# A two-layer attention and mixture-of-experts kernel on 8 cores: a new order of work on every engine, and idle products on TensorE

## The chip, the cores and the metric

The kernel runs on the 8 cores of one Trainium2 chip. The cores share nothing: each takes 2 of 16 sequences of 256 tokens (128 features) and its own copy of all weights. The time is device microseconds (us) of the slowest core.

## What is computed

Layer 0 is an attention of 16 heads (8 wide) with relative positions, and a feed-forward block with 8 experts. Layer 1 is an attention without positions, and a block that has an attention of its own and again 8 experts. Cut to what matters:

```python
# layer 0: attention with relative positions, clipped to -64..8
q, k, v = proj(Wq, bq), proj(Wk, bk), proj(Wv, bv)
attn = einsum('bhld,bhrd->bhlr', q, k) * scale
rel  = einsum('bhld,lrd->bhlr', q, dist_emb[clip(r - l, -64, 8) + 64]) * scale
out  = softmax(attn + rel) @ v;  out = out @ Wo.T + bo
# layer 0: feed-forward: x = x + n + (n @ mix_w + mix_b), then top 2 of 8 experts
h = silu(einsum('td,edf->tef', n, w1) + b1)
y = einsum('tef,efd->ted', h, w2) + b2;  out = einsum('te,ted->td', combine, y)
# layer 1: a plain attention; beside it a block with its own attention, experts with gelu, layer norms
```

## The kernel before

**Tiling.** A core has B = 2 sequences of T = 2 tiles of 128 tokens. There are six attentions: 0 and 1 are those of layer 0, with relative positions, 2 to 5 those of layer 1 (two for each sequence). An attention is cut into 4 slots, a slot into 2 units. For attentions 0 and 1 the unit k takes `scores.2k` and `scores.2k+1` on TensorE (one for each 128 keys), `partial_max` on VectorE, `turn_max` on TensorE, `minus_max` on VectorE, `shift` on GpSimd, `subtract` on TensorE, `exp` on ScalarE. Two units make a slot: `values`, `take_values` (ScalarE), `turn_values`, `divide` (VectorE). Units alternate between two score banks of PSUM. Before an attention 0 or 1 has scores, its queries are spread: eight expansions in two groups of four (`spread.0` to `spread.3` for the first half of the heads, `spread.4` to `spread.7` for the second), each followed by `mask_spread` on VectorE, and `mask` on GpSimd copies the queries by head.

**Attentions 2 to 5** take `qk` (both projections, TensorE), `high` (ScalarE), `low` (VectorE), then on SyncE `put` (a store to DRAM) and `copies` (six loads back, spread over the partitions). Then come eight `most` products (a first pass that gives each row's maximum, read by `take_most`), `maxima`, and eight `score` products that `exp` reads.

**Experts.** Each of 4 mixtures (f = 0 to 3) has 16 `up` products, numbered through as `up.0` to `up.63`, and 16 `down`. An `up` waits until the activation of the one before has freed `up_bank`; `hidden` on ScalarE reads it (with `tanh` there and `silu` on VectorE in layer 0, with the gelu table in layer 1).

**What sets the order.** Each engine has a handwritten string of words in `ORDER`, which it works through in order; semaphores between the engines are set by what the words need. An engine that waits holds up every word behind it. One PSUM bank, `small`, is shared by many products on TensorE (`turn_x`, `turn_hid`, `v`, `q` and `k` of attention 1, `qk`, `mix`, `logits`, half of the first four expansions and all later ones): each of them waits until VectorE or ScalarE has read the one before. `down_bank` is shared by `turn_max`, `turn_values`, half of the `down` products and the other half of the first four expansions; `free_down_bank` waits for their readers.

**Names and lines.** `turn` is L839, `by_token` L847 (`v`, `mix`, `logits`, `o`), `project` L855, `spread_queries` L871, `scores` L902 to L915, `turn_max` L949, `subtract` L956, `turn_values` L994, `project_both` L1002 (`qk`), `most` L1016, `score` L1030, `up` L1064, `down` L1083. On VectorE `mask_spread` is L1244, `low_parts` L1259 (`q_low`, `k_low`), `partial_max` L1270, `minus_max` L1283, `low` L1326 and L1330. On ScalarE `exp` is L592, `hidden` of layer 1 L569, the table load L579. On GpSimd `mask` is L740, `place_values` L770, `root` L714. A helper `fill` is there, but no word of `ORDER` calls it.

Of the kernel before, what the change touches and what calls it, by code (L numbers as in the profile page):

```python
# [13 lines left out]
P = 128  # L14
# [77 lines left out]
        down.6 spread.10 scores.12 turn_max.5 scores.13 turn_gates.0 up.10 subtract.5 turn_max.6 b2.0 up.11 scores.14
        scores.15 up.12 spread.11 subtract.6 turn_max.7 down.7 down.8 down.9 values.2 spread.12 scores.16 spread.13
        subtract.7 scores.17 turn_values.2 down.10 spread.14 down.11 turn_max.8 scores.18 values.3 spread.15 subtract.8
        scores.19 turn_values.3 turn_n1.1 up.13 scores.20 up.14 turn_max.9 turn_ao.0 scores.21 mix.1 down.12 down.13
        subtract.9 o.0 turn_max.10 up.15 values.4 scores.22 subtract.10 scores.23 down.14 down.15 turn_hid.1 turn_max.11
        scores.24 logits.1 scores.25 subtract.11 up.16 turn_x.2 turn_values.4 scores.26 turn_max.12 up.17 scores.27 qk.2
        subtract.12 up.18 turn_max.13 values.5 scores.28 scores.29 v.2 turn_values.5 subtract.13 v.3 up.19 values.6
        turn_max.14 scores.30 scores.31 turn_gates.1 up.20 b2.1 subtract.14 turn_max.15 up.21 turn_values.6 qk.3 most.0
        subtract.15 up.22 down.16 most.1 values.7 most.2 most.3 down.17 down.18 most.4 up.23 turn_values.7 down.19  # L100
        most.5 most.6 turn_ao.1 up.24 down.20 down.21 up.25 most.7 o.1 up.26 down.22 most.8 most.9 up.27 turn_most.2
        down.23 down.24 down.25 most.10 most.11 up.28 down.26 most.12 down.27 score.0 up.29 score.1 most.13 up.30
        most.14 most.15 values.8 up.31 down.28 score.2 score.3 down.29 down.30 turn_most.3 down.31 score.4 score.5
        turn_values.8 values.9 score.6 score.7 values.10 turn_x.3 turn_values.9 score.8 score.9 qk.4 turn_values.10
        values.11 score.10 score.11 turn_values.11 values.12 turn_ao.2 score.12 score.13 o.2 turn_values.12 values.13
        qk.5 values.14 score.14 score.15 turn_values.13 turn_hid.2 turn_values.14 logits.2 up.32 values.15 most.16
        most.17 v.4 up.33 most.18 turn_values.15 most.19 up.34 turn_ao.3 up.35 most.20 most.21 o.3 up.36 down.32
        turn_gates.2 up.37 down.33 most.22 most.23 up.38 b2.2 down.34 most.24 most.25 up.39 down.35 most.26 up.40
        most.27 turn_most.4 down.36 up.41 most.28 most.29 down.37 up.42 down.38 most.30 most.31 up.43 down.39 down.40
        score.16 score.17 down.41 down.42 down.43 turn_most.5 score.18 score.19 values.16 v.5 score.20 score.21  # L110
        values.17 turn_values.16 score.22 score.23 turn_values.17 values.18 score.24 score.25 turn_values.18 values.19
# [95 lines left out]
def build(nc, a, out):  # L207
# [4 lines left out]
    with ctx:  # L212
# [613 lines left out]
        def _(pe):  # L826
# [241 lines left out]
            def down(i):  # L1068
# [523 lines left out]
```

## Time and profile before

| | us |
|---|---|
| median of 3 runs | 284.73 |
| lowest, highest | 284.15, 285.58 |
| the profiled execution | 284.13 |
| its span on the slowest core (core 0) | 282.3 |
| spans of cores 1 to 7 | 278.3 to 281.5 |

Busy shares of core 0 are 90% for TensorE (253.6 us), 68% for VectorE, 56% for ScalarE and 22% for GpSimd. The span runs from the first to the last instruction of a core; 1.8 us of the profiled execution lie outside it. A share of busy time is an average over stages: a matmul at half the clock counts as busy for twice as long, so the clock column of the windows has to be read beside it.

### The profile page before, as it was taken

To read this page: it belongs to the slowest core of one execution; us is meant where nothing else is said; L and a number is where in the kernel's file an instruction comes from. 1 tells how busy PE (TensorE), PEld (TensorE's weight loads), DVE (VectorE), ACT (ScalarE), POOL (GpSimd) and SP (SyncE) were. 2 spreads that over 40 slices of the span, in tenths; PEclk is the share of its full clock that TensorE was granted. 3 is DMA by queue.
4 is the path that set the end of the run, shared out by engine and by line. 5 is a ranking of instruction groups with operands and counts; after the bars stand their busy time and mean duration, and the time that the engine had idled before them with its cause. 6 is when DMAs were issued, how large, how long until landed. Compare 5 with 4: busy or idle time off the path is not lost.

```text
span 282.3 us, 6203 instructions; the slowest of 8 cores (278.3 to 282.3 us)
## 1 busy us (share of the span) xinstructions
PE 253.6 (90%) x2344; PEld 214.0 (76%) x2344; DVE 192.9 (68%) x474; ACT 158.1 (56%) x309; POOL 61.2 (22%) x70
## 2 busy tenths in 40 slices
PE   0849599899999999999999999879999999999991
PEld 0639478689799978877888777556878767899891
DVE  3688879878787888989899863684688314434324
ACT  2500356673543554668364889782435799992350
POOL 6682323112362553241000020400000003000000
PEclk9977799999999999999999999985999999999998
DMA  6999990000000000131300001540000000000000
GB/s 150 265 308 226 296 277 19 3 0 2 2 2 0 2 0 2 77 113 63 117 11 19 2 19 77 183 120 0 1 20 1 21 2 2 0 2 19 3 0 19
DMA packets 13516, 17.27 MB, mean 61 GB/s; under 512 B 2016, under 2 KB 8560, under 8 KB 13488
## 3 DMA queue, kind: packets, MB, share of 16 engines
q1 hardware_dynamic: 12688, 16.50, 20.0%
q10 hardware_dynamic: 800, 0.39, 0.6%
q8 instruction: 19, 0.31, 0.4%
q14 instruction: 9, 0.07, 0.1%
HBM read 14.00 MB, written 2.36 MB: 58 GB/s over the span
## 4 chain that ended last, share of the span: by engine, by line
PE 70%; DVE 15%; ACT 6%; issue 5%; POOL 1%; DMA 1%; DVEq 1%; ACTq 0%; POOLq 0%
PE up_bank L1064 14%; PE value_bank L1083 9%; PE down_bank L1083 9%; PE score L1064 6%; PE score L915 5%; PE small L847 4%; PE score L1016 3%; PE value_bank L982 3%; PE score L902 2%; PE score L956 2%; PE value_bank L975 2%; DVE hT L1389 2%; PE score L1030 2%; PE small L839 2%; DVE pm L1270 2%
## 5 line engine op out<-in xcount | busy, mean ns | idle before, releaser
L592 ACT ACTIVATE probs<-score 128x1024 f32<-128x1024 f32 x48 | 47.6, 1024 | 12.1 <-PE score L956 8.7
L1064 PE MATMUL up_bank<-hidT,w 128*128 128x256 f32 x176 | 50.1, 409 | 2.4 <-ACT hT L569 2.0
L1310 DVE TENSOR_REDUCE most<-score 128x4 f32<-128x1024 f32 x32 | 38.1, 1221 | 4.0 <-PE score L1016 2.7
L714 POOL TENSOR_TENSOR rstd<-ve,half 128x2 f32<-128x2 f32 x12 | 8.5, 710 | 148.0 <-DVE ve L1210 147.9
L567 ACT ACTIVATE half_up<-up_bank,half_b 128x256 f32<-128x256 f32 x64 | 26.8, 472 | 22.0 <-PE up_bank L1064 21.8
L1064 PEld LDWEIGHTS up_bank<-hidT,w 128*128 128x128 f32 x176 | 31.7, 199 | 8.7 <-ACT hT L569 2.8
L1083 PE MATMUL value_bank<-w,hT 128*128 128x128 f32 x256 | 33.1, 276 | 1.2 <-DVE hT L1389 1.2
L1083 PE MATMUL down_bank<-w,hT 128*128 128x128 f32 x256 | 33.3, 279 | 0.0
L1083 PEld LDWEIGHTS value_bank<-w,hT 128*128 128x128 f32 x256 | 31.2, 192 | 2.4 <-DVE hT L1389 1.6
L1083 PEld LDWEIGHTS down_bank<-w,hT 128*128 128x128 f32 x256 | 31.7, 195 | 1.5 <-issue 0.4
L1389 DVE SCALAR_TENSOR_TENSOR hT<-tanh_up,half_up 128x512 f32<-128x512 f32 x32 | 26.1, 822 | 4.2 <-ACT tanh_up L575 3.0
L750 POOL TENSOR_TENSOR shift<-nm,const 16x512 fp32r<-16x512 f32 x16 | 17.0, 1061 | 48.3 <-DVE nm L1283 48.1
L1270 DVE TRANSPOSE_TENSOR_REDUCE pm<-score 128x16 f32<-128x512 f32 x32 | 22.6, 710 | 3.3 <-PE score L915 2.0
L915 PE MATMUL score<-qx,toep 128*128 128x128 f32 x168 | 23.9, 285 | 0.0
L915 PEld LDWEIGHTS score<-qx,toep 128*128 128x128 f32 x168 | 22.1, 202 | 0.0
L575 ACT ACTIVATE tanh_up<-half_up 128x512 f32<-128x512 f32 x32 | 20.2, 631 | 1.0
L569 ACT ACTIVATE hT<-score,b 128x256 f32<-128x256 f32 x40 | 15.7, 479 | 7.0 <-PE score L1064 6.8
L569 ACT ACTIVATE hT<-up_bank,b 128x256 f32<-128x256 f32 x24 | 10.0, 468 | 17.1 <-PE up_bank L1064 17.1
L1064 PE MATMUL score<-hidT,w 128*128 128x256 f32 x80 | 18.9, 382 | 0.0
L740 POOL TENSOR_TENSOR qm<-qs,const 128x1024 fp32r<-128x1024 f32 x8 | 15.6, 1947 | 11.3 <-PE score L915 11.0
L982 PE MATMUL value_bank<-probs,vz 128*32 128x128 f32 x512 | 17.3, 275 | 0.4 <-DVEq L1413 0.3
L902 PE MATMUL score<-qm,ks 128*128 128x256 f32 x64 | 16.5, 342 | 0.0
(170 smaller groups left out, 396.5 us busy)
## 6 DMA issues: line engine op xcount, KB each, us to landing
w<-in_L_ffn_w SPq DMA_DIRECT2D x2, 1024.0 KB, 10.7
w<-in_L_ffn_We SPq DMA_DIRECT2D x2, 1024.0 KB, 10.5
by_head<-halves SPq DMA_DIRECT2D x4, 512.0 KB, 3.4
ks<-by_head SPq DMA_DIRECT2D x12, 128.0 KB, 3.1
qs<-by_head SPq DMA_DIRECT2D x12, 128.0 KB, 2.9
qs<-mostT SPq DMA_DIRECT2D x4, 128.0 KB, 2.6
rows<-in_rows SPq DMA_DIRECT2D x1, 448.0 KB, 4.4
rows<-in_rows SPq DMA_DIRECT2D x1, 320.0 KB, 5.3
```

Of the source, the lines that this page charges most:

```text
L567: last = act.activation(half_up[:, i % 2, ft % 2, :], src, ACT.Identity, scale=0.5, bias=half_b1[:, at])
L569: last = act.activation(hT[:, e % HIDDEN, ft, :], src, ACT.Gelu, bias=b1[:, 1, at])
L575: act.activation(tanh_up[:, i % 2, :, :], half_up[:, i % 2, :, :], ACT.Tanh).then_inc(tanh_done.sem, 1)
L592: act.activation(probs[:, x % KEPT, :], src[:, :], ACT.Exp, scale=SCALE).then_inc(probs_ready.sem, 1)
L902: last = pe.matmul(view[:, group * GH:(group + 1) * GH, :], ks[:, att % 2, PAIR * heads + group, kb * P:(kb + 1) * P], qm[:, s % 2, group, ...
L915: last = pe.matmul(view[:, :, m * RHO:(m + 1) * RHO], toep[:, at:at + P], qx[:, s // T % 2, :, l0:l0 + RHO], start=False, stop=True, skip_ ...
L982: last = pe.matmul(values_out[GD * n:GD * (n + 1), 0:P], vz[:, att % 2, kb, u, PAIR * (z % G) + e, :], p[:, at:at + P], start=u == kb == 0 ...
L1064: last = pe.matmul(hidden_bank(i)[:, (ft % 2) * L:(ft % 2 + 1) * L], w1[:, layer_of(f), e, ft * P:(ft + 1) * P], hidT[:, f % B, :], start= ...
L1083: last = pe.matmul(down_out[place][:, t * D:(t + 1) * D], hT[:, e % HIDDEN, ft, t * P:(t + 1) * P], w2[:, layer_of(f), e, ft, :], start=ft ...
L1270: last = v.tensor_reduce(pm[:, k % 2, kb * 16:(kb + 1) * 16], score_of(("scores", k))[:, kb * UH * U:(kb + 1) * UH * U].rearrange("p (b c) ...
L1310: v.tensor_reduce(most[:, att % 2, :, PAIR * jp:PAIR * jp + PAIR, g].rearrange("p t e -> p e t"), score_of(("most", m)).rearrange("p (e t ...
L1389: v.scalar_tensor_tensor(hT[:, e % HIDDEN, 2 * pair:2 * pair + 2, :], tanh_up[:, i % 2, :, :], 1.0, half_up[:, i % 2, :, :], ALU.add, ALU. ...
```

## The change

All four strings of `ORDER` are rewritten (`sync` stays), `fill` now multiplies 512 columns in place of 128, and 12 words `fill.N` stand in the string of TensorE. Those before `scores.3` write a half of a score bank which nobody has filled yet; those later write the last quarter of `down_bank`, after `free_down_bank`.

```diff
     "tensor": """
-        turn_x.0 q.0 k.0 turn_n1.0 k.1 q.1 spread.0 spread.1 mix.0 spread.2 spread.3 v.0 scores.0 scores.1
+        fill.10 turn_x.0 fill.2 q.0 v.0 k.0 turn_n1.0 k.1 q.1 spread.0 spread.1 fill.3 spread.2 fill.1 spread.3 fill.1
+        mix.0 fill.2 scores.0 scores.1 spread.4 scores.2 scores.3 turn_max.0 spread.5 turn_max.1 spread.6 subtract.0
...
@@
-                    pe.matmul(bank, ones[:, :], ones[:, :], start=True, stop=True)
+                    pe.matmul(bank, ones[:, :], shift[:, 1, :, :].rearrange("p a b -> p (a b)"), start=True, stop=True)
@@
             pe.wait_ge(ones_ready, 1)
+            pe.wait_ge(shift_ready, 1)
...
                     if ("scores", 3) not in begun:
-                        fill(i, score[1][:, 512:512 + P])
+                        fill(i, score[1][:, 512:1024])
+                    elif ("up", 0) not in begun:
+                        pe.wait_ge(k_split.sem, k_split.at(0, 2))
+                        fill(i, up_bank[:, :])
                     else:
-                        pe.wait_ge(k_split.sem, k_split.at(0, 2))
-                        fill(i, up_bank[:, 0:P])
+                        free_down_bank()
+                        for _ in range(i):
+                            pe.matmul(down_bank[:, 3 * P:], eye, eye, start=True, stop=True)
```

On VectorE the four `mask_spread` of the first half now stand together ahead of `add_mix.0`, `take_v.0` stands ahead of `q_low.0`, and `q_low.2` and `q_low.3` come after the first six units' maxima have begun. On GpSimd `root.1` and `far` come ahead of `spread_copy`, `place` (L770) comes ahead of `mask.0`, and `mask.2` ahead of `shift.0`. On ScalarE `high.4` moves from between `exp.25` and `take_values.11` to between `exp.28` and `exp.29`, on VectorE `low.4` from before `divide.11` to behind `norm_x1.2`, and `low.5` from behind `norm_x1.2` to behind `take_most.16`.

Three places on TensorE. The first is the start: `turn_x.0`, the projections `q.0` (L855 into score), `k.0`, `k.1`, `q.1`, and the first expansions. Before:

```order
L839 MATMUL small<-eye,xn 128x128 x2
L855 MATMUL score<-xT,wq 128x256 x2
L855 MATMUL score<-xT,wk 128x256 x2
L839 MATMUL small<-eye,n 128x128 x2
L855 MATMUL up_bank<-xT,wk 128x256 x2
L855 MATMUL value_bank<-xT,wq 128x256 x2
L871 MATMUL small<-qs,spread 128x256 x2
L871 MATMUL down_bank<-qs,spread 128x256 x2
L847 MATMUL small<-mixw,n1T 128x128 x2
L871 MATMUL small<-qs,spread 128x256 x2
L871 MATMUL down_bank<-qs,spread 128x256 x2
L847 MATMUL small<-wv,xT 128x128 x2
```

And now, where L945 are the idle products, from the first of them to the second pair of expansions:

```order
L945 MATMUL score<-shift,ones 128x512 x10
L840 MATMUL small<-eye,xn 128x128 x2
L945 MATMUL score<-shift,ones 128x512 x2
L856 MATMUL score<-xT,wq 128x256 x2
L848 MATMUL small<-wv,xT 128x128 x2
L856 MATMUL score<-xT,wk 128x256 x2
L840 MATMUL small<-eye,n 128x128 x2
...
L872 MATMUL down_bank<-qs,spread 128x256 x2
L945 MATMUL score<-shift,ones 128x512 x3
L872 MATMUL small<-qs,spread 128x256 x2
L945 MATMUL score<-shift,ones 128x512
L872 MATMUL down_bank<-qs,spread 128x256 x2
```

The value projection `v.0` (`small<-wv,xT`) went from the end to behind `q.0`, the mix product behind all four expansions, and idle products stand in between.

The second place is TensorE between the first two `subtract` (L956) and the first `up`. Before, from `turn_max.0`:

```order
L949 MATMUL down_bank<-eye,pm 16x128
L902 MATMUL score<-qm,ks 128x256 x2
L909 MATMUL score<-qm,far_keys 128x4x48 x2
L915 MATMUL score<-qx,toep 128x8x16
L855 MATMUL small<-xT,wq 128x256 x2
L956 MATMUL score<-shift,ones 128x512 x2
L855 MATMUL small<-xT,wq 128x256 x2
L902 MATMUL score<-qm,ks 128x256 x2
L915 MATMUL score<-qx,toep 128x8x16 x4
L949 MATMUL down_bank<-eye,pm 16x128
```

And now, from `turn_max.0`:

```order
L950 MATMUL down_bank<-eye,pm 16x128
L872 MATMUL small<-qs,spread 128x256 x2
L950 MATMUL down_bank<-eye,pm 16x128
L872 MATMUL small<-qs,spread 128x256 x2
L957 MATMUL score<-shift,ones 128x512 x4
L872 MATMUL small<-qs,spread 128x256 x2
L903 MATMUL score<-qm,ks 128x256 x2
```

The projections `q.2` and `q.3` of attention 1 (`small<-xT,wq`) no longer stand around `subtract.0`; expansions of attention 0 stand there, and `subtract.1` follows `subtract.0` at once.

The third place is TensorE around the first `most` of attention 4 (L1016) and `up.34`. Before, from `up.32`:

```order
L1064 MATMUL up_bank<-hidT,w 128x256 x2
L982 MATMUL value_bank<-probs,vz 32x128 x16
L1016 MATMUL score<-ks,qs 128x256 x8
L847 MATMUL small<-wv,xT 128x128 x2
L1064 MATMUL up_bank<-hidT,w 128x256 x2
L1016 MATMUL score<-ks,qs 128x256 x4
L994 MATMUL down_bank<-eye,pv 128x128
L1016 MATMUL score<-ks,qs 128x256 x4
L1064 MATMUL up_bank<-hidT,w 128x256 x2
```

And now, from `up.32`:

```order
L1065 MATMUL up_bank<-hidT,w 128x256 x2
L848 MATMUL small<-wv,xT 128x128 x2
L983 MATMUL value_bank<-probs,vz 32x128 x16
L1102 MATMUL down_bank<-eye 128x128 x4
L1065 MATMUL up_bank<-hidT,w 128x256 x2
L995 MATMUL down_bank<-eye,pv 128x128
L1003 MATMUL small<-xT,wqk 128x256 x2
L1102 MATMUL down_bank<-eye 128x128 x5
L1017 MATMUL score<-ks,qs 128x256 x8
L1065 MATMUL up_bank<-hidT,w 128x256 x2
```

`most.16` (x8 is two words, of 4 matmuls each) went from ahead of `up.33` to behind it, with `qk.5` and nine idle products between `values.15` and it.

## Rows read from the trace of the kernel before

**Rows 1.** Spans of the cores, with the mean granted clock of TensorE.

```profile
core 0: 282.3 us, clock 0.961
core 5: 281.5 us, clock 0.968
```

**Rows 2.** Windows: length, busy us of each engine (instructions), granted clock, DMA share, GB/s.

```profile
17.90:24.60 6.70, 5.58 (x26) 5.32 (x26) 5.57 (x13) 0.10 (x1) 2.80 (x4) 0.50 1.07 320
31.70:34.60 2.90, 2.77 (x9) 2.44 (x10) 2.64 (x10) 0.68 (x2) 0.69 (x1) 0.50 1.03 299
188.70:198.30 9.60, 8.59 (x29) 6.31 (x30) 5.58 (x12) 3.12 (x11) 0.00 (x0) 0.50 0.12 36
...
8.00:11.40 3.40, 3.40 (x10) 2.73 (x11) 2.09 (x5) 0.84 (x3) 2.12 (x4) 1.00 0.97 221
42.00:186.00 144.00, 139.88 (x1411) 118.19 (x1410) 117.50 (x262) 89.33 (x168) 35.76 (x32) 1.00 0.11 36
```

**Rows 3.** TensorE's timeline at the start: start, us, instruction, [idle before, releaser].

```profile
7.88 2.05 PE L855 MATMUL score<-xT,wq 128*128 128x256 f32 x4 [0.56 <-ACT xT L521]
...
12.28 1.03 PE L855 MATMUL value_bank<-xT,wq 128*128 128x256 f32 x4
...
16.20 0.68 PE L847 MATMUL small<-mixw,n1T 128*128 128x128 f32 x4 [2.43 <-DVEq L1194]
...
20.70 0.77 PE L902 MATMUL score<-qm,ks 128*128 128x256 f32 x2
...
28.02 0.73 PE L956 MATMUL score<-shift,ones 128*128 128x512 f32 x2
31.83 2.05 PE L855 MATMUL small<-xT,wq 128*128 128x256 f32 x4 [3.08 <-DVEq L1194]
...
35.69 1.05 PE L915 MATMUL score<-qx,toep 128*128 128x128 f32 x8
...
38.76 1.11 PE L1064 MATMUL up_bank<-hidT,w 128*128 128x256 f32 x4
...
42.11 1.08 PE L975 MATMUL value_bank<-probs,vp 128*32 128x128 f32 x32
```

**Rows 4.** VectorE's timeline at the start, same columns.

```profile
14.10 1.18 DVE L1210 TENSOR_SCALAR ve<-mv 128x2 f32<-128x2 f32 x1
...
19.80 0.69 DVE L1244 TENSOR_TENSOR qx<-down_bank,const 128x512 f32<-128x512 f32 x1
```

**Rows 5.** ScalarE's timeline at the start: the first two `exp`.

```profile
29.05 1.02 ACT L592 ACTIVATE probs<-score 128x1024 f32<-128x1024 f32 x1
...
38.24 1.02 ACT L592 ACTIVATE probs<-score 128x1024 f32<-128x1024 f32 x1
```

**Rows 6.** GpSimd's timeline at the start.

```profile
13.36 3.86 POOL L740 TENSOR_TENSOR qm<-qs,const 128x1024 fp32r<-128x1024 f32 x2
...
18.65 1.80 POOL L770 MEMSET vz<- 128x2048 f32 x1
```

**Rows 7.** Landing of the value weights of attention 0 on core 1: last figure, us from issue.

```profile
wv<-in_L_attn_Wv ACTq DMA_DIRECT2D x1, 64.0 KB, 9.2
```

**Rows 8.** TensorE's timeline late: the first `most` and `up.34`.

```profile
183.97 0.51 PE L1016 MATMUL score<-ks,qs 32*128 32x256 f32 x8
...
189.21 2.07 PE L1064 MATMUL up_bank<-hidT,w 128*128 128x256 f32 x4 [1.48 <-ACT hT L569]
```

**Rows 9.** VectorE late: `low.5`.

```profile
179.20 0.87 DVE L1330 SCALAR_TENSOR_TENSOR halves<-small,cols,halves 128x256 fp32r<-128x256 f32 x2
```

**Rows 10.** SyncE late: `put.4` and `copies.4`; last the page's row on copies, us to landing.

```profile
173.30 0.33 SPq L475 DMA_DIRECT2D by_head<-halves  x1
176.04 2.80 SPq L484 DMA_DIRECT2D ks<-by_head  x3
178.89 1.90 SPq L484 DMA_DIRECT2D qs<-by_head  x3
...
qs<-by_head SPq DMA_DIRECT2D x12, 128.0 KB, 2.9
```

More of the change, by code:

```diff
@@ L92 @@
[L92 to L111, printed above, removed]
@@ new lines @@
+        mix.0 fill.2 scores.0 scores.1 spread.4 scores.2 scores.3 turn_max.0 spread.5 turn_max.1 spread.6 subtract.0
+        subtract.1 spread.7 scores.4 scores.5 turn_x.1 scores.6 scores.7 turn_hid.0 values.0 k.2 turn_max.2 up.0
+        turn_values.0 up.1 subtract.2 logits.0 up.2 turn_max.3 scores.8 v.1 up.3 subtract.3 scores.9 up.4 turn_n1.1
+        values.1 turn_max.4 up.5 mix.1 scores.10 down.0 q.2 subtract.4 scores.11 down.1 down.2 up.6 turn_max.5 scores.12
+        up.7 scores.13 turn_hid.1 down.3 q.3 down.4 down.5 down.6 down.7 turn_max.6 spread.8 up.8 subtract.5 spread.9
@@ new lines @@
+        subtract.12 turn_max.13 up.17 logits.1 values.4 up.18 subtract.13 scores.28 turn_x.2 turn_values.4 scores.29
+        qk.2 up.19 scores.30 scores.31 up.20 turn_max.14 qk.3 values.5 up.21 turn_max.15 values.6 subtract.14
+        turn_values.5 up.22 v.2 turn_values.6 subtract.15 up.23 v.3 most.0 most.1 values.7 down.16 down.17 most.2 most.3
+        turn_gates.1 up.24 down.18 down.19 most.4 most.5 up.25 down.20 down.21 up.26 most.6 most.7 down.22 down.23
+        down.24 most.8 down.25 most.9 turn_most.2 up.27 most.10 b2.1 up.28 most.11 score.0 up.29 down.26 most.12 most.13
@@ new lines @@
+        up.30 turn_values.7 down.27 score.1 up.31 most.14 most.15 values.8 turn_ao.1 down.28 down.29 o.1 score.2 score.3
+        down.30 turn_most.3 down.31 score.4 score.5 turn_values.8 values.9 score.6 score.7 values.10 turn_x.3
+        turn_values.9 score.8 score.9 values.11 v.4 turn_values.10 fill.2 turn_values.11 values.12 turn_ao.2 score.10
+        score.11 turn_values.12 o.2 fill.1 score.12 qk.4 score.13 values.13 score.14 score.15 turn_hid.2 values.14
+        turn_values.13 logits.2 turn_values.14 up.32 v.5 values.15 fill.4 up.33 turn_values.15 qk.5 fill.5 most.16
@@ L138 @@
+        take_values.22 take_hid.3 hidden.44 hidden.45 hidden.46 hidden.47 hidden.48 hidden.49 router_exp.3 hidden.50
+        top_exp.3 hidden.51 hidden.52 take_values.23 hidden.53 hidden.54 hidden.55 hidden.56 take_gates.3 hidden.57
+        hidden.58 hidden.59 hidden.60 hidden.61 hidden.62 hidden.63 take_ao.5
     """,
     "vector": """
[L140 to L141 removed]
@@ L162 @@
-        take_most.31 add.19 split_most.5 add.20 add.21 take_v.5 divide.16 divide.17 divide.18 divide.19 add_o.4
-        divide.20 var_x1.3 norm_x1.3 divide.21 take_logits.3 router.3 add.22 compare.3 choose.3 add.23 var_acc.2
-        norm_acc.2 add.24 add.25 add.26 add.27 divide.22 add.28 add.29 divide.23 add.30 add_b2.3 add.31 var_acc.3
+        var_x.0 norm_x.0 var_n1.0 norm_n1.0 bias0.0 take_v.0 q_low.0 k_low.0 var_x.1 mask_spread.0 mask_spread.1
+        mask_spread.2 mask_spread.3 add_mix.0 q_low.1 partial_max.0 partial_max.1 mask_spread.4 partial_max.2
```

110 lines of the change are left out of this document (57 added, 53 removed).

## The prediction

> **What bounds the kernel now.** I read the cores first, then the windows, then each engine's timeline where the windows show a loss. The slowest core is core 0 with 282.3 us, the next is core 5 with 281.5 [rows 1]. From 42 to 186 us TensorE is busy for 139.88 of 144.00 us, all of it at the full clock [rows 2]: there it is the bound, and an edit can win at most the 4.1 us of idle time. So whatever is won before 42 us is kept, provided that TensorE then has its work ready. Three stretches stand at a granted clock of 0.50, that is 1.2 GHz: 17.9 to 24.6, 31.7 to 34.6 and 188.7 to 198.3, with 5.58, 2.77 and 8.59 us of TensorE work; half of each sum, 2.8, 1.4 and 4.3 us, is what the clock costs [rows 2]. Each follows a hole: 2.43 us before the mix product at 16.20, 3.08 us before `q.3` at 31.83, 1.48 us before `up.34` at 189.21 [rows 3, 8]. A fourth loss hides behind a granted clock of 1.00: `q.0` takes 2.05 us at 7.88, where the same four records of `q.1` take 1.03 at 12.28 [rows 2, 3]. The span holds 253.6 us of TensorE work, so with 6.7 us before its first product and some 6 after its last, the losses are in the start and around 189.
>
> **The start, part by part.** The ten idle products of `fill.10` can run from 1.9 us (when GpSimd has cleared `shift`) to the first transpose at 6.7. Two `subtract` matmuls of the same size take 0.73 us with their pipeline [rows 3], so ten take 2.5 to 4.5 us at the two clocks and are out of the way. They warm the engine: `q.0` and `k.0` fall by 1.0 and 0.7 us. The granted clock's row taken alone says 1.00 there, and by it this gain would be nothing; I go by the durations. The Trainium skill (TensorE: Matmul & The Clock Gate, What's actually happening) says that the default state is the throttled one and that activity releases it. By that page the gain is real, and by the clock column it is nil; the trace's 2.05 against 1.03 agrees with the page.
>
> The gain does not go straight to the end of the start, as VectorE is the limit there: `take_v.0` (about 0.5) now stands ahead of `q_low.0`, and the bias sums before it end at 11.2. What does move it is VectorE's order. Before, `add_mix.0` and `k_low.1` stood between the second and the third `mask_spread`, and the last ended at 19.80 + 0.69 = 20.5; `scores.0` began at 20.70 [rows 3, 4]. Walking the new queue with these durations (`q_low.0` from 11.7, `k_low.0`, `var_x.1`, then four `mask_spread` of 0.69 from 15.5, since the last small operation of `var_x.1` took 1.18 us while GpSimd worked [rows 4] and GpSimd works there still; each is held a little by its expansion), the last ends at 18.7 and `scores.0` begins at 18.9: 1.8 us earlier. On GpSimd `place` (1.80 and two small ones) is now ahead of `mask.0` (half of 3.86) [rows 6]: that mask ends near 17.9, one us inside the cover of the expansions; were the cover gone, it would cost its excess only.
>
> The fills between the expansions, 3, 1, 1 and 2, cost 0.2 us each at the full clock, 1.5 in all, in gaps that sum to 2.9. They can keep the clock up, so the first four `scores`, 20.70 to 26.9 before with `v.0`, `turn_x.1` and `v.1` between, take 3.4 us of work at the full clock (eight records of 128 columns take 1.05 [rows 3]), 18.9 to 22.8 with one expansion. Then the largest step: `subtract.0` came at 28.02 and `exp.0` at 29.05, but `exp.1` only at 38.24, since `q.3`, `scores.4` and `scores.5` stood ahead of `subtract.1` and `q.3` waited 3.08 us for VectorE [rows 3, 5]. Now `subtract.1` follows at once, and no product of attention 1 waits there. `shift.0` waits for `mask.2` (1.9, from 22.8), so `subtract.0` comes at 25.8, `subtract.1` at 26.9. From 27.3: one expansion 0.4, `scores.4` to `scores.7` 3.8, `turn_x.1` and `turn_hid.0` 0.5, `values.0` 1.0 (1.08 with its pipeline [rows 3]), `k.2` 0.9 and `turn_max.2` 0.2 give `up.0` at 34.1, against 38.76 [rows 3]: 4.7 us earlier.
>
> By then more is done: four expansions (1.7), two `scores` (1.5), `values.0` (1.0) and `k.2` (0.9), 5.2 with rounding, less `v.1`, `q.2`, `q.3` and `logits.0`, 2.5: a surplus of 2.7 us. Work done early is worth its time only if nothing runs short; VectorE, busy for 117.50 of 144 [rows 2], has by the same count a surplus of 0.4. I take half, 1.3. The start gives 4.7 + 1.3 = **6.0 us**, with 4.0 (no surplus, some clock lost) and 7.4 as ends.
>
> **42 to 186.** Everything is reordered, but the same work is there and 4.1 us of idle time was all there was to win. New waits cost, shorter ones gain: 0, from +1.5 to -1.
>
> **Around 189.** `low.4` now stands where `low.5` stood, behind `norm_x1.2`, so it ends near 179.7 (`low.5` ended at 179.20 + 0.87 [rows 9]); all times here are those of before, without the start's gain. The chain from there is in the rows of attention 4: `put.4` at 173.30, first copy issued at 176.04, so 2.7; issues of 2.80 and 1.90, the last copy landing 2.9 after the last issue began [rows 10]: 179.8 + 2.7 + 4.1 + 2.9 = 189.5. The first `most` stood at 183.97 [rows 8] and now waits till 189.5, with `up.34` behind it at 190.0 in place of 189.21. That is +0.8. Three table loads on ScalarE held `up.34` before and hold it still, so its own wait would last till 189.2 in any case; `v.5` (0.6) moved forward and `most.18` and `most.19` (0.5) moved back cancel. `low.5`, behind `take_most.16`, ends near 192; the same chain lands `copies.5` at 202, where TensorE has work until about 200.5 before `most.24`: between 0 and 1.5, I take +0.7. Together **+1.5 us**, from 0.5 to 2.5.
>
> The nine idle products there (0.22 each, 2.0 in all) lie inside the hole. They may keep the clock from falling at 188.7, worth up to 4.3 us on core 0; but the other cores are close behind: with core 0 mended alone, the slowest is core 5, 0.8 us better [rows 1, 2]. The `most` still waits for 1.3 us behind them. I take **-1.5**, with 0 and -4.3 as ends.
>
> **The sum.** 282.3 - 6.0 + 0 + 1.5 - 1.5 = 276.3 us. With the 1.8 outside the span the profiled execution would be 278.1, and as the median of before lies 0.6 above its profiled execution, the median is **278.7 us**.
>
> **Rivals.**
> *All holes closed.* The late stretch is gone on all cores (-2.8 more) and the whole surplus is kept (-1.4): 274.5. For it: the slots of the idle products are at the holes. Against it: the wait for `copies.4` is outside their reach. Chance 0.15.
> *The idle products do not hold the clock.* VectorE is then still the limit of the start, but the first scores run at 1.2 GHz: of the 6.0 the clock's 2.8 + 1.4, a part of it in waits anyway, so 3.0, is lost, and the late credit of 1.5: 283.2. For it: between 23 and 27 us the walk leaves waits of 0.4 to 1.2 us on TensorE with no idle product in them, and holes came before each slow stretch. Chance 0.17.
> *The odd cores gain less.* On core 1 the value weights land 9.2 us after their issue at 2.8, at 12.0 [rows 7], and `v.0` now stands ahead of `k.0`; TensorE sits from 8.9 to 12.0. Before, those cores were held there too, by `root.1` behind the late `spread`. With the wait 1.5 us longer than on core 0's walk, the slowest core is at 280.2 in the measured time. Chance 0.13.
> *Slower than before.* One mechanism, the copies behind `low.4`: if they land 2 us later than 189.5, TensorE idles over 3 us, the clock falls as it did after 3.08 us at 31.83 [rows 3], a stretch like the 9.60 us costs 4.3 on cores that had none, and attention 5 repeats the wait (2 us). It decides from 6.0 us in all; 0.8 + 2 + 4.3 + 2 = 9.1, less 6.0 is +3.1, without the -1.5: 287.8. Against it: the landings of both copies before agree within a few tenths. Chance 0.07.
>
> **Chances and range.** My forecast has 0.48. A measurement tells half a per cent, so the bounds are 283.3 and 286.2. Faster: 0.48 + 0.15 + 0.13 and half of the second rival, 0.84 in all; same 0.10; slower 0.06. The range takes in the ends of the start (4.0 to 7.4) and of the clock term: 274.5 to 283.3.
>
> **What would show it.** `scores.0` near 19 and `up.0` near 34; a granted clock of 1.00 from 14 to 28; `exp.1` next to `exp.0`; no more than 5 us of idle time on TensorE in the 144 us that follow; `most.16` waiting for a copy that lands ten us behind `low.4`, with `up.34` behind it. Wrong would be the prediction where `up.0` is on time but TensorE's idle time in the middle grows by the same amount, since VectorE could not follow; or where a slow stretch appears after 23 us.

## The result and the profile after

| | before | after |
|---|---|---|
| median, us (runs) | 284.56 (4) | 282.02 (4) |
| lowest, highest | 284.15, 285.58 | 280.57, 282.46 |
| the profiled execution | 284.13 | 282.46 |

The ratio of after to before is 0.987, with a 95% interval of 0.983 to 0.992: 0.8 to 1.7% faster, 2.5 us by the medians. A second set of runs of the same kernel (the last experiment) gave 281.94 us and 0.989 (0.985 to 0.994). The prediction said 278.7 us: faster, and inside its range, but the gain is less than half of the 6.0 us that it promised. Single executions of several kernels (one of 28 of before, 316.51 us) had the four cores of one die at a mean clock of 0.80 to 0.89 and took some 30 us longer; the ratios leave out such executions.

The cores of after, spans and granted clock, against [rows 1]; the slowest is another core now:

```profile
core 0: 279.2 us, clock 0.986
...
core 4: 276.3 us, clock 0.982
core 5: 280.7 us, clock 0.984
```

The windows of core 0. The first three rows are the three slow stretches of [rows 2], the next two are where the clock is low now, then come the first projections, the middle, and the stretch around 189:

```profile
17.90:24.60 6.70, 6.63 (x39) 6.14 (x40) 5.09 (x10) 0.00 (x0) 3.56 (x4) 0.75 0.98 265
31.70:34.60 2.90, 2.90 (x24) 2.90 (x23) 2.68 (x8) 0.20 (x1) 0.42 (x1) 0.84 0.63 116
188.70:198.30 9.60, 9.60 (x75) 8.05 (x75) 8.71 (x11) 2.90 (x7) 0.00 (x0) 1.00 0.30 102
19.00:22.80 3.80, 3.80 (x20) 3.61 (x19) 2.37 (x6) 0.00 (x0) 2.54 (x3) 0.55 0.92 281
29.40:32.50 3.10, 3.10 (x12) 2.66 (x13) 2.66 (x9) 1.72 (x2) 0.69 (x1) 0.50 0.79 182
...
42.00:186.00 144.00, 139.97 (x1381) 119.04 (x1381) 113.47 (x272) 90.44 (x174) 35.07 (x31) 1.00 0.14 43
```

The middle is as full as before (4.03 us idle against 4.12), the late stretch at 1.2 GHz is gone on this core, and the start has two stretches at 1.2 GHz as it had before. The first is about 3.4 us long (0.55 is the mean over a window of 3.80, part of it at 1.00) instead of 6.7, the second at least 3.1 instead of 2.9. TensorE's timeline of core 0 at the start, against [rows 3]:

```profile
2.01 4.08 PE L945 MATMUL score<-shift,ones 128*128 128x512 f32 x10 [2.01 <-POOL shift L698]
...
7.74 1.10 PE L856 MATMUL score<-xT,wq 128*128 128x256 f32 x4
10.20 0.71 PE L848 MATMUL small<-wv,xT 128*128 128x128 f32 x4 [1.35 <-DMA wv<-in_L_attn_Wv]
...
17.06 0.47 PE L872 MATMUL small<-qs,spread 128*128 128x256 f32 x2 [2.02 <-DVEq L1200]
...
20.12 0.63 PE L903 MATMUL score<-qm,ks 128*128 128x256 f32 x2
20.55 1.91 PE L916 MATMUL score<-qx,toep 128*128 128x128 f32 x8
...
27.25 0.27 PE L950 MATMUL down_bank<-eye,pm 128*16 128x128 f32 x1 [1.89 <-DVE pm L1283]
...
28.33 0.70 PE L957 MATMUL score<-shift,ones 128*128 128x512 f32 x2
29.37 1.22 PE L957 MATMUL score<-shift,ones 128*128 128x512 f32 x2 [0.33 <-POOL shift L751]
...
38.21 1.03 PE L1065 MATMUL up_bank<-hidT,w 128*128 128x256 f32 x4
```

`q.0` takes 1.10 us where it took 2.05: the cold start is gone. `v.0` (L848) waits 1.35 us for its weight. The engine then waits 2.02 us ahead of the third expansion, and eight `scores` records take 1.91 us (1.05 at the full clock), since the clock has fallen all the same. VectorE, GpSimd and ScalarE on the same core, against [rows 4 to 6]; each fence is the timeline of one engine:

```profile
14.51 1.62 DVE L1216 TENSOR_SCALAR ve<-mv 128x2 f32<-128x2 f32 x1
16.16 0.69 DVE L1250 TENSOR_TENSOR qx<-small,const 128x512 f32<-128x512 f32 x1
...
31.12 0.17 DVE L1216 TENSOR_SCALAR ve<-mv 128x2 f32<-128x2 f32 x1
```

```profile
14.30 1.81 POOL L771 MEMSET vz<- 128x2048 f32 x1
...
16.61 3.87 POOL L741 TENSOR_TENSOR qm<-qs,const 128x1024 fp32r<-128x1024 f32 x2
...
25.18 1.89 POOL L741 TENSOR_TENSOR qm<-qs,const 128x1024 fp32r<-128x1024 f32 x1 [3.47 <-PE score L916]
27.15 2.16 POOL L751 TENSOR_TENSOR shift<-nm,const 16x512 fp32r<-16x512 f32 x2
```

```profile
29.07 1.02 ACT L593 ACTIVATE probs<-score 128x1024 f32<-128x1024 f32 x1 [14.28 <-PE score L957]
30.62 1.02 ACT L593 ACTIVATE probs<-score 128x1024 f32<-128x1024 f32 x1 [0.53 <-PE score L957]
```

The memset of `place` holds the last small operation of `var_x.1` (two elements a partition) for 1.62 us, which takes 0.17 with GpSimd idle. `shift.0` stands behind `mask.2`, which may not begin before the `scores` that read its buffer are done. So `exp.0` comes no earlier than before, while `exp.1` comes 7.6 us earlier. On core 5, the slowest, `v.0` waits 3.43 us and the clock is down at once:

```profile
7.67 1.10 PE L856 MATMUL score<-xT,wq 128*128 128x256 f32 x4
12.21 1.05 PE L848 MATMUL small<-wv,xT 128*128 128x128 f32 x4 [3.43 <-DMA wv<-in_L_attn_Wv]
13.05 1.91 PE L856 MATMUL score<-xT,wk 128*128 128x256 f32 x4
```

Late, core 0, TensorE, against [rows 8]:

```profile
186.03 1.33 PE L1102 MATMUL down_bank<-eye 128*128 128x128 f32 x10
188.54 0.52 PE L1017 MATMUL score<-ks,qs 32*128 32x256 f32 x8 [1.19 <-DMA qs<-by_head]
188.99 1.13 PE L1065 MATMUL up_bank<-hidT,w 128*128 128x256 f32 x4
```

**All eight cores.** Core 0 misleads as a yardstick: before, its first `up` (38.76) was among the earliest, and the others' stood at up to 41.54. The table has medians over the eight cores, from TensorE's timelines: the start of `up.0`, of the first `most` (L1017 here), of the first `up` that is written to a score bank, and the end of the last product.

| us | `up.0` | first `most` | `up` into score | end |
|---|---|---|---|---|
| before | 39.84 | 130.10 | 235.53 | 275.17 |
| after | 37.01 | 128.10 | 232.97 | 272.39 |
| after, second set | 36.41 | 127.57 | 233.69 | 273.12 |

The start gives 2.8 to 3.4 us, and 2.0 to 2.8 of it is left at the first `most` and at the end. One core of one execution can mislead: in the second set core 0 has its `up.0` at 36.22, 2.5 us before its start in the kernel before, where the first set has 38.21.

### The profile page after: what moved, and what is told of

Its sections match the earlier page's. It is cut to its first block, busy times and chain, and to the rows that moved or that the text cites. A ratio compares the mean times of both kernels' runs of the same rounds, so it can differ in the third digit from the quotient of the medians.

```text
span 280.7 us, 6295 instructions; the slowest of 8 cores (276.3 to 280.7 us)
## 1 busy us (share of the span) xinstructions
PE 257.7 (92%) x2387; PEld 216.9 (77%) x2387; DVE 189.9 (68%) x474; ACT 157.8 (56%) x309; POOL 62.2 (22%) x70
## 4 chain that ended last, share of the span: by engine, by line
PE 73%; DVE 10%; DMA 6%; ACT 4%; issue 3%; SPq 1%; POOL 1%; ACTq 1%; DVEq 0%; POOLq 0%
PE up_bank L1065 13%; PE down_bank L1084 10%; PE value_bank L1084 9%; PE score L1065 6%; PE score L916 5%; PE value_bank L983 4%; DMA wv<-in_L_attn_Wv 3%; PE small L848 3%; PE score L1017 3%; PE score L957 3%; PE value_bank L976 3%; PE score L1031 2%; PE score L903 2%; DVE pm L1276 2%; PE small L840 2%
## 5 line engine op out<-in xcount | busy, mean ns | idle before, releaser
L1065 PE MATMUL up_bank<-hidT,w 128*128 128x256 f32 x176 | 46.9, 389 | 0.8 <-ACT half_up L568 0.4
L1065 PEld LDWEIGHTS up_bank<-hidT,w 128*128 128x128 f32 x176 | 30.2, 190 | 6.3 <-ACT half_up L568 1.8
L1084 PEld LDWEIGHTS down_bank<-w,hT 128*128 128x128 f32 x256 | 31.1, 192 | 1.5 <-issue 0.2
L1395 DVE SCALAR_TENSOR_TENSOR hT<-tanh_up,half_up 128x512 f32<-128x512 f32 x32 | 22.4, 705 | 3.7 <-ACT tanh_up L576 2.9
L916 PE MATMUL score<-qx,toep 128*128 128x128 f32 x168 | 22.7, 275 | 0.0
L916 PEld LDWEIGHTS score<-qx,toep 128*128 128x128 f32 x168 | 20.8, 191 | 0.0
L1065 PEld LDWEIGHTS score<-hidT,w 128*128 128x128 f32 x80 | 14.5, 191 | 1.8 <-issue 0.2
## 6 DMA issues: line engine op xcount, KB each, us to landing
w<-in_L_ffn_w SPq DMA_DIRECT2D x2, 1024.0 KB, 11.5
```

Source lines behind the costliest of these rows:

```text
L916: last = pe.matmul(view[:, :, m * RHO:(m + 1) * RHO], toep[:, at:at + P], qx[:, s // T % 2, :, l0:l0 + RHO], start=False, stop=True, skip_ ...
L1065: last = pe.matmul(hidden_bank(i)[:, (ft % 2) * L:(ft % 2 + 1) * L], w1[:, layer_of(f), e, ft * P:(ft + 1) * P], hidT[:, f % B, :], start= ...
L1084: last = pe.matmul(down_out[place][:, t * D:(t + 1) * D], hT[:, e % HIDDEN, ft, t * P:(t + 1) * P], w2[:, layer_of(f), e, ft, :], start=ft ...
L1395: v.scalar_tensor_tensor(hT[:, e % HIDDEN, 2 * pair:2 * pair + 2, :], tanh_up[:, i % 2, :, :], 1.0, half_up[:, i % 2, :, :], ALU.add, ALU. ...
```

## The experiments

Each time is a median, and each ratio is to the kernel before, run beside it.

### Which part of the order

The queues of all engines can be cut at one place near 168 us (behind `score.9`, `exp.24`, `divide.10`, `clear.5`), where old and new order have done the same words. `e1_first_part` is the new order up to the cut and the old one behind it; `e2_second_part` is the reverse.

```diff
 # e1_first_part, against after
-    "tensor": new up to score.9, new behind it
+    "tensor": new up to score.9, old behind it
 # e2_second_part, against after
-    "tensor": new up to score.9, new behind it
+    "tensor": old up to score.9, new behind it
```

> The changed queues up to the two products of attention 3's ninth score (about 168 us), from there on the queues of before; the idle products of the start stay. Theory A (the start and the second part both bring something): 2 us under before, 0.6 to 1 us over the changed kernel, since the third transpose of x stood 1.8 us earlier on core 0 in the changed trace. Theory B (the whole gain is in the second part, where the slow stretch at 189 us is gone): within 0.5 us of before.

> The queues of before up to about 168 us, and from there the changed ones with their 12 idle products. Theory A: 1 us under before. Theory B: 2.5 to 3.5 us under before, as much as the changed kernel.

Measured: `e1_first_part` 282.87 us, ratio 0.990 (0.985 to 0.994); `e2_second_part` 285.21 us, ratio 1.001 (0.998 to 1.003). The gain is in the part before 168 us; the later move of `low.4`, `qk.4` and the late idle products bring nothing by themselves that these intervals could tell.

### Order or clock

`e3_no_idle` is the changed kernel without any `fill`. `e4_old_order_idle` is the old order with idle products in its holes.

```diff
 # e4_old_order_idle, "tensor", old order
+fill.10 turn_x.0 fill.2 ... +fill.10 mix.0 ... +fill.3 spread.2 ... +fill.4 v.0 ... +fill.13 q.3
+... fill.10 up.34
```

> The changed kernel without any idle product, order unchanged. If the idle products hold the clock: cold first projections again (1.7 us of TensorE work, hidden in part), a slow stretch after the hole at 15 to 17 us and one after 187 us; 1.5 to 4 us over the changed kernel. If the clock falls anyway where it matters, or lies hidden behind VectorE: within 0.5 us of it.

> The queues of before with idle products alone: 10 ahead of the first transpose, 2 behind it, 10 ahead of the mix product, 3 and 4 around the next pair of expansions, 13 ahead of q.3, 10 small ones ahead of up.34. If the clock is what the old order loses (2.8 + 1.4 + 4.3 us in the three slow stretches of core 0): 2 to 5 us under before. If VectorE hides it: within 1 us of before.

Measured: `e3_no_idle` 283.34 us, ratio 0.993 (0.990 to 0.996); `e4_old_order_idle` 285.88 us, ratio 1.002 (0.999 to 1.006). Read alone, these say that the order is worth about 2 us and the clock nothing outside the new order. The medians over the cores say more:

| us | `up.0` | first `most` | `up` into score | end |
|---|---|---|---|---|
| before | 39.84 | 130.10 | 235.53 | 275.17 |
| `e3_no_idle` | 38.03 | 129.42 | 233.90 | 273.34 |
| `e4_old_order_idle` | 38.18 | 128.45 | 236.93 | 276.55 |
| `e1_first_part` | 36.72 | 127.84 | 232.18 | 271.79 |
| `e2_second_part` | 40.05 | 130.31 | 237.52 | 276.96 |

Either measure alone wins 1.7 to 1.8 us at `up.0`, both together 2.8 to 3.1. In `e4_old_order_idle` the whole start of core 0 has the full clock, and its first `most` is 1.65 us early by the medians; that kernel loses it, and 1.4 us more, late. TensorE's timeline of its core 6 shows where:

```profile
187.16 0.81 PE L1019 MATMUL score<-ks,qs 32*128 32x256 f32 x8 [3.76 <-DMA qs<-by_head]
187.90 1.22 PE L850 MATMUL small<-wv,xT 128*128 128x128 f32 x4
...
192.61 4.43 PE L1104 MATMUL down_bank<-eye 128*128 128x128 f32 x20
196.88 1.03 PE L1067 MATMUL up_bank<-hidT,w 128*128 128x256 f32 x4
```

The first `most` waits 3.76 us for its copies and the clock falls. The ten idle products (20 records) now take 4.43 us right ahead of `up.34`, where at the full clock they would take at most 2.7 (ten such records take 1.33 in after): work that was meant to hold the clock is in the way once it has fallen. The window of core 0 of the same kernel has no clock loss at the start:

```profile
0.00:42.00 42.00, 33.54 (x170) 26.34 (x171) 29.18 (x81) 12.86 (x26) 21.91 (x33) 1.00 0.83 214
```

and yet its `up.0` is at 39.06, against 38.76 before. One core of one execution says little here: its landings differ from those of the trace before, and only the medians over the cores show the 1.7 us.

### The wait of `v.0`, and GpSimd's order

```diff
 # e5_v0_late, "tensor"
-fill.2 q.0 v.0 k.0 ... spread.0 spread.1 fill.3 spread.2
+fill.2 q.0 k.0 ... spread.0 spread.1 v.0 fill.3 spread.2
 # "vector": take_v.0 from ahead of q_low.0 to behind mask_spread.1
 # e6_gpsimd, "gpsimd"
-gain_n1.0 place.0 mask.0 mask.1 half_b1.0 root.2 mask.2 shift.0 shift.1
+gain_n1.0 mask.0 mask.1 place.0 half_b1.0 root.2 shift.0 mask.2 shift.1
 # e8_both_more_idle: both edits, and on "tensor"
-fill.3 spread.2 ... scores.3 turn_max.0 spread.5 turn_max.1
+fill.4 spread.2 ... scores.3 fill.6 turn_max.0 spread.5 fill.6 turn_max.1
```

> The changed kernel with v.0 alone taken back from its new place: on TensorE it stands behind spread.1 (was: between q.0 and k.0), its addition take_v.0 on VectorE behind mask_spread.1 (was: ahead of q_low.0). In the changed kernel v.0 waited 1.35 us for the weight wv on core 0 and about 3 us on core 5, with everything behind it on TensorE. Theory A (that wait is a part of what the start did not give): on core 0 spread.0 and up.0 come 1 to 1.5 us earlier (up.0 at 37 instead of 38.21), on core 5 up to 3, and the time falls by 1 us or more against the changed kernel, to about 281.0. Rival B (VectorE and GpSimd set the start, the additions of mask_spread and the maxima, not TensorE): scores.0 stays within 0.4 us of 20.1, up.0 within 0.5 of 38.2, and the time is that of the changed kernel, 282.0.

> The changed kernel with two steps of GpSimd put elsewhere: place.0 (the memset of 1.81 us) behind mask.1 instead of ahead of mask.0, and mask.2 behind shift.0 instead of ahead of it. In the changed kernel shift.0 stood behind mask.2, which took its turn at 25.2 us, so that subtract.0 came at 28.3 and exp.0 at 29.07. Theory A: subtract.0 at about 26.5 and exp.0 at 27.3, the last addition of var_x.1 no longer 1.62 us but near 0.1, scores.0 1.5 us earlier, up.0 near 36.5, and the time about 280.5 to 281. Rival B: what is won ahead of exp.0 is waited for again behind it (ScalarE and VectorE have no surplus of work there, the next scores need spread.5 and its masks), up.0 within 0.5 us of 38.2 and the time 282.0.

> The changed kernel with both edits above (v.0 behind spread.1; place.0 behind mask.1 and mask.2 behind shift.0) and more idle products: 4 instead of 3 ahead of spread.2, 6 ahead of turn_max.0 and 6 ahead of turn_max.1, where TensorE's clock fell again in the changed kernel (19.0 to 22.8 and 29.4 to 32.5 us on core 0); the ones behind scores.3 are written to the bank of the values. Theory A: granted clock 1.00 from 8 to 40 us on most cores, scores.0 at 18.5 to 19, exp.0 near 27, up.0 at 36, and the time 279.5 to 280.5, below the changed kernel by 0.5% or more. Rival B: the waits on VectorE and GpSimd hold the start, so up.0 stays at 37.5 to 38.2 and the time at 281.5 to 282.5. If the added products themselves are in the way, exp.0 comes later than 29.07 and the time above 282.5.

`e6_gpsimd` gave 285.01 us, ratio 0.997 (0.993 to 1.000). On core 0 `subtract.0` came at 26.65, 1.68 earlier, and `up.0` at 38.22, as before the edit. That is rival B's number. The last small operation of `var_x.1` was no shorter, since now the masks run beside it, and `norm_x.1` fell under `mask.2`. VectorE's timeline of core 0:

```profile
13.39 1.84 DVE L1219 TENSOR_SCALAR ve<-mv 128x2 f32<-128x2 f32 x1
...
26.49 2.18 DVE L1226 TENSOR_SCALAR xn<-X,mv,rstd 128x128 f32<-128x128 f32 x2
```

In after the latter takes 1.34 us. But on core 0 the wait is TensorE's own. `subtract.1` stands behind `mask.2` now and won only 0.73 of the 1.68 us (28.64 against 29.37), and from there to `up.0` TensorE had no idle time in either kernel: it took 9.58 us where it took 8.84, since its clock was at 1.2 GHz from 26.7 to 33.5. The windows of core 0, of `e6_gpsimd`:

```profile
26.70:33.52 6.82, 5.83 (x23) 4.69 (x23) 6.31 (x15) 2.05 (x2) 2.50 (x3) 0.50 0.89 161
28.64:38.22 9.58, 9.58 (x79) 8.58 (x80) 8.73 (x24) 2.44 (x5) 3.28 (x3) 0.75 1.00 245
```

and of after:

```profile
29.37:38.21 8.84, 8.84 (x79) 7.84 (x80) 8.15 (x24) 3.08 (x5) 3.15 (x3) 0.81 0.84 234
```

So rival B's reason, that VectorE and ScalarE have no surplus there, is not what held core 0; the clock took back what was won. Over the cores `up.0` is even later, 38.92. Putting `place.0` and `mask.2` back brings nothing.

`e5_v0_late` gave 300.6 us, ratio 1.051 (1.046 to 1.058), and `e8_both_more_idle` 301.7, 1.062 (1.055 to 1.068). Neither theory had that. The profiled execution of `e5_v0_late` shows cores of both kinds:

```profile
core 3: 275.7 us, clock 0.993
core 4: 294.7 us, clock 0.892
core 5: 297.5 us, clock 0.880
core 6: 280.3 us, clock 0.980
```

and the windows of core 4 show a third value of the granted clock, 0.81, neither 1.2 nor 2.4 GHz:

```profile
8.00:12.00 4.00, 4.00 (x21) 3.21 (x20) 3.41 (x10) 3.02 (x8) 2.43 (x5) 1.00 0.83 208
12.50:14.00 1.50, 0.00 (x0) 0.00 (x0) 1.33 (x3) 0.14 (x1) 1.44 (x2) 0.81 1.06 375
14.00:171.00 157.00, 151.64 (x1109) 131.93 (x1109) 118.77 (x259) 72.31 (x142) 44.32 (x39) 0.81 0.24 71
171.50:186.00 14.50, 13.95 (x221) 11.15 (x219) 9.61 (x28) 10.88 (x19) 1.76 (x2) 1.00 0.05 11
```

Core 0 of the same execution did 1377 matmuls in 148.88 busy us of the same long window, core 4 did 1109 in 151.64. In `e8_both_more_idle` every core of the profiled execution has it, and 42 to 100 us holds 410 matmuls on core 0 instead of the 467 of after. In the seven and six runs of the two kernels 80 of 104 cores had a mean clock of 0.88 to 0.90, and always in pairs (0 and 1, 2 and 3, and so on). On the six cores of `e5_v0_late` without it `up.0` is at 37.3 by the median, as in after (37.0): so theory A's gain did not come. The experiment does not show that the wait was harmless, as another took its place: on five of the eight cores the first expansion waited 1.06 to 2.92 us for `spread`. The new order puts `far` on GpSimd ahead of the copy of `spread`, and `far` waits for `toep`. TensorE, then GpSimd, of core 2:

```profile
14.55 0.80 PE L875 MATMUL small<-qs,spread 128*128 128x256 f32 x2 [2.88 <-POOL spread L805]
```

```profile
12.73 0.40 POOL L784 CAST far_keys<-far 128x256 fp32r<-128x256 f32 x1 [4.35 <-DMA toep<-in_toep]
...
13.88 0.61 POOL L805 CAST spread<-spread_once 64x512 fp32r<-64x512 f32 x1
```

In the kernel before, GpSimd made that copy first, at 8.61 on core 2. In after no core's first expansion waits for it, since TensorE is late itself. No run takes `far` back, so what the start would give without either wait is not shown.

### The second pair of queries alone

```diff
 # e7_queries_late, old order, no fill
-turn_max.0 scores.3 q.2 subtract.0 q.3 scores.4 turn_max.1 scores.5 turn_hid.0 subtract.1
+turn_max.0 scores.3 turn_max.1 subtract.0 scores.4 subtract.1 scores.5 turn_hid.0
+... scores.8 q.2 up.7 scores.9 q.3
```

> The old order, no idle products, with one step of the change alone: the second pair of queries late and the second softmax early. q.2 and q.3 (TensorE) and high_q.2 and high_q.3 (ScalarE) go behind scores.8 and scores.9 with q_low.2 and q_low.3 (VectorE) and the norm behind them; turn_max.1 goes behind scores.3, subtract.1 behind scores.4, minus_max.1 behind partial_max.3, exp.1 ahead of take_hid.0. Theory A (this step is the gain of the first part): exp.1 comes at 31 to 33 us instead of 38.24, up.0 at 37 to 38, and the time is about 283.0 to 283.5, near what the first part alone gave (282.87). Rival B (the gain is spread over the order from 40 to 168 us, the start gives nothing): exp.1 early just as well, and the time 284.5 to 285.5, that of the kernel before.

Measured: 297.54 us, ratio 1.039 (1.033 to 1.044). Both theories missed. `exp.1` came at 36.94 by the median over the cores (39.33 before), but `exp.0` fell from 30.23 to 32.47, because `turn_max.1` now stood ahead of `subtract.0` and waited for VectorE (2.75 us on core 0). And the norm, moved to 50 us, opened a hole further on. VectorE, then TensorE, of core 0:

```profile
49.96 2.27 DVE L1225 TENSOR_SCALAR n<-xn,mv,rstd 128x128 f32<-128x128 f32 x2 [0.87 <-POOL rstd L717]
```

```profile
53.96 0.47 PE L874 MATMUL small<-qs,spread 128*128 128x256 f32 x2 [3.04 <-DVEq L1202]
...
56.08 2.08 PE L1086 MATMUL value_bank<-w,hT 128*128 128x128 f32 x8 [1.19 <-DVE hT L1397]
```

The clock went to 1.2 GHz after that wait, with another wait of 1.19 behind it. From `up.0` to the first `most` core 0 took 101.4 us where it took 90.3 before; 5.9 of these 11.1 are added idle time, the rest is added busy time, with the two moved queries and the fallen clock in it. The experiment does not price the step it was made for; it shows what a step costs when only half of its neighbours are moved along.

### Is it the unbroken start?

In `e5_v0_late` and `e8_both_more_idle` TensorE had worked with hardly a pause from 2.01 us on, up to 11.5 us or later, when the clock went to 0.81 at 12.1 to 12.6; on most cores of after the wait of `v.0` lies in between. Four runs, on another chip, ask for the cause and for the worth of the idle products.

```diff
 # e9_pause_filled, "tensor"
-q.0 v.0 k.0
+q.0 fill.6 v.0 k.0
```

`e10_v0_late_no_idle` is `e5_v0_late` without any `fill`, `e11_late_idle_only` is after without those ahead of `turn_hid.0`, and `e12_changed_again` is after once more.

> The changed kernel with one edit: six more idle products right ahead of v.0, so that TensorE works through the time in which v.0 waited for the weight wv (1.35 us on core 0, from 8.84 to 10.20 us). With v.0 late (the run before) TensorE worked from 2.01 to 12.32 us without a pause on core 4 and its granted clock went to 0.81 at 12.4 us and stayed there until 171.5. Theory A (it is this unbroken start at full clock that brings the level of 0.81, whatever the order behind it): most cores show 0.81 from about 12 to 171 us, and the time is 298 to 302 us. Rival B (0.81 came with the late v.0, by what its place does to the order behind 12 us): granted clock 1.00 on 42 to 160 us on all cores, and 282 to 283 us.

> v.0 behind spread.1 and take_v.0 behind mask_spread.1 as in the run with v.0 late, but without any idle product. TensorE then begins near 4 to 6 us with turn_x.0 and has no idle products ahead of q.0. Theory A (0.81 needs the unbroken start, and that is made of idle products): no core at 0.81, the time near that of the changed order without idle products, 282.5 to 283.5 us. Rival B (the place of v.0 brings it by itself): cores at 0.81 and 298 us or more.

> The changed kernel without the idle products of the start (all ahead of turn_hid.0), with those behind it. Without any, the time was 283.34 us, with all 282.02. Theory A (the 1.3 us between them come from the start, where the clock is 0.92 instead of 0.88): 283.3. Rival B (they come from the late ones, which keep the clock at 1.00 from 186 to 206 us): 282.0.

> The changed kernel once more, beside the three above, since its own time was taken in other runs (282.02 us, ratio to before 0.987) and the kernel before was 1.5 us slower in the runs of e5 to e8 than in those of e1 to e4. Both theories: ratio to before 0.985 to 0.990; no core at a granted clock of 0.81, since the wait of v.0 leaves a pause on every core. A core at 0.81 here would say that the changed kernel itself stands at the edge.

| | us | ratio (95%) | `up.0` | first `most` | end |
|---|---|---|---|---|---|
| `e9_pause_filled` | 282.61 | 0.991 (0.988 to 0.995) | 37.16 | 128.27 | 271.98 |
| `e10_v0_late_no_idle` | 285.15 | 0.996 (0.991 to 1.000) | 38.95 | 130.11 | 273.44 |
| `e11_late_idle_only` | 283.15 | 0.994 (0.990 to 0.997) | 38.87 | 130.02 | 273.87 |
| `e12_changed_again` | 281.94 | 0.989 (0.985 to 0.994) | 36.41 | 127.57 | 273.12 |

`e9_pause_filled` had no core below 0.97 in 12 runs (96 cores), though its TensorE started as unbroken as in `e5_v0_late`. Its core 1, windows:

```profile
6.60:14.50 7.90, 7.76 (x40) 6.09 (x39) 5.50 (x20) 4.01 (x10) 4.40 (x7) 1.00 0.89 195
42.00:171.00 129.00, 125.49 (x1211) 107.76 (x1209) 105.43 (x235) 76.19 (x151) 31.97 (x27) 1.00 0.12 36
```

So theory A, that an unbroken start alone brings 0.81, falls. The traces of the other kernels say the same: core 7 of `e5_v0_late` was busy for 10.29 of 10.40 us from 2.01 to 12.41, and core 3 of `e12_changed_again` for 11.57 of 11.76 from 2.01 to 13.77, and both kept to 1.00 from 42 to 171 us. So the expectation that the wait of `v.0` leaves a pause on every core of after was wrong too.

What stands: on the chip of `e5_v0_late`, with `v.0` late and idle products, 40 of 56 cores had a mean clock of 0.88 to 0.90, and every execution had some. `e6_gpsimd`, on the same chip with the same idle products and `v.0` early, had low cores in one of 12 executions (320.84 us, four cores of a die at 0.81 to 0.83). What stays open is why, and whether it needs that chip or the idle products: `e10_v0_late_no_idle`, without them and on the other chip, had low cores in one of 12 (312.51 us; 0.82, 0.82, 0.91 and 0.90).

`e11_late_idle_only` is as slow as `e3_no_idle`: the late idle products bring nothing, and those of the start bring 1.2 us in the time and 2.5 at `up.0`. The intervals of the two ratios overlap, but the table of the cores agrees.

None of these kernels beats after. `e1_first_part` ends earliest in its profiled execution (271.79, and that execution took 280.04 us), but over its six runs its median is 282.87.

## Why the prediction was right, and where it was not

**The start: direction right, size wrong.** The term that failed is "the start gives 4.7 + 1.3 = 6.0 us". Measured at `up.0` it is 0.55 us on core 0 and 2.8 by the median over the cores, and 2.0 of it is left at the first `most`. The 3.2 us by which the median falls short are about the miss of 3.3 us between 278.7 and 282.02, since the other terms came to nearly nothing, as forecast. By its steps, on core 0 of the first profiled execution:
- The idle products warm the engine: right, `q.0` fell by 0.95 us. The column of the granted clock is 1.00 in both kernels, and by it nothing would have been won. The Trainium skill (TensorE: Matmul & The Clock Gate, What's actually happening) says that the throttled state is the default and that activity releases it; the 2.05 and 1.10 us agree with that.
- `q_low.0` from 11.7: measured 11.75. The last small operation of `var_x.1` was taken from [rows 4] at 1.18; it took 1.62, with a memset beside it instead of a mask.
- `scores.0` at 18.9: measured 20.12. VectorE's last expansion ended at 19.25, but the mix product and two idle products stand ahead of `scores.0` on TensorE, and these two, at 1.2 GHz, took the engine from 19.12 to 20.12 where I had 0.4.
- `subtract.0` at 25.8: measured 28.33. I began `mask.2` at 22.8; it had to wait for `scores.3` until 25.18, and `shift.0` stood behind it. `scores.3` itself ran at the full clock, but the first scores had begun 1.2 us late and ran at 1.2 GHz, where the idle products were to keep the clock up. `e6_gpsimd` took `mask.2` out of `shift.0`'s way and won nothing at `up.0`, as `subtract.1` and the clock took it back.
- From `subtract.0` to `up.0` I had 8.3 us, measured 9.9: the clock is at 0.50 from 29.4 to 32.5.
- The "surplus of 2.7 us, I take half": it never showed. By the medians, 2.8 us at `up.0` had become 2.0 at the first `most`.
- `far` ahead of the copy of `spread` has no term in the prediction. It held nothing in after, but `e5_v0_late` shows that it is the next wait behind that of `v.0`.

A likely deeper error, argued and not tested, is the one yardstick: I walked core 0, whose start before was among the best (38.76 against a median of 39.84), with the old trace's landings, and a walk with few waits in it gives the earliest time, not the usual one.

**The rivals.** "The idle products do not hold the clock" (283.2, chance 0.17) is half of what happened: two stretches at 1.2 GHz on core 0, as its waits of 0.4 to 1.2 us between 23 and 27 us foretold; and without the idle products of the start the time is 283.15 to 283.34. "The odd cores gain less" named the wait of `v.0` for its weight; it is there, 3.43 us on core 5, but it came on even cores too (1.35 on core 0), and taking it away moved the median `up.0` by nothing, as the wait for `spread` took its place on five cores. "Slower than before" did not occur: the last copy was there at 188.54, 10.8 us behind the end of `low.4` (177.07 + 0.68 in VectorE's timeline), where I had 9.7: 1.1 us more, not the 2 of that rival.

**The middle, 0**: right on idle time, 4.03 against 4.12 us.

**Around 189, +1.5 - 1.5**: the wait for the first copies was there, 1.19 us at 188.54, and `up.34` began at 188.99 where it began at 189.21 [rows 8], so the +0.8 was not; the wait ahead of `most.24` was not there either. The stretch at 1.2 GHz vanished on core 0. But `e2_second_part` and `e11_late_idle_only` say that all this together is worth nothing in the time: the sum of 0 was right, but by luck, as +1.5 and -1.5 were each nearly nothing.

## What to carry to other kernels

Before costing a new order, take the milestones of all cores, and walk the slowest as well as the best: a walk along one core with few waits overstates the gain, here by a factor of two (6.0 us against 2.8). Idle products pay where TensorE would begin cold and where they end before the work behind them is ready; where a wait of unknown length comes first, the clock falls anyway and they are paid for at half speed. Taking away one wait shows the next: `v.0` moved, and `spread` was late. A change that keeps TensorE fuller should be looked at for a granted clock between the two levels over the whole span, in several runs and on more than one chip.

## What the runs showed of the hardware

**A third level of the clock.** In the profiled executions of `e5_v0_late` and `e8_both_more_idle` the granted clock went to 0.81 at 12.1 to 12.6 us and came back to 1.00 at 171.4 to 172.3 us while the work went on; it cost some 15 to 20 us of span. It struck pairs of cores: in the execution shown 4 and 5 had it and 6 and 7 of the same die did not. The Trainium skill (TensorE: Matmul & The Clock Gate, Seeing it yourself) describes a limiter of peak current that takes a die to 13/16 of 2.4 GHz, which is 0.81. The level agrees with the trace; that a whole die falls together does not in these two kernels, and here the measurement decides. What set it off is not settled: two kernels, the ones with `v.0` late and idle products, both on one chip, had it in every one of their 13 executions. But low cores came in single executions of six others, on all three chips, each time all four of one die and none of the other: before (one of 28 of the first experiments), `e3_no_idle` (two of 11), `e6_gpsimd`, `e7_queries_late`, `e10_v0_late_no_idle` and `e11_late_idle_only` (one each), with mean clocks of 0.79 to 0.91. That a whole die fell is what the Trainium skill says (TensorE: Matmul & The Clock Gate, Seeing it yourself); no trace shows them, so whether their level is 0.81 is open.

**Small operations on VectorE beside GpSimd.** One `TENSOR_SCALAR` of two elements a partition took 0.17 us with GpSimd idle, 1.62 beside a memset and 1.84 beside a mask; two of 128 columns took 0.60 and, beside masks, up to 2.27. This moved with GpSimd's work and did not vanish by reordering.

**Landings.** In the two profiled executions of after `v.0` began between 8.56 and 12.21 us; where it waited, it waited for its 64 KB, on even and odd cores alike.
